# The experts' first layer in 32-column stationary tiles, in a fused attention and mixture-of-experts kernel

### What does this kernel compute?

```python
b, s, d = x.shape
t = x.reshape(-1, d)
logits = t @ switch_w + switch_b
route_prob = jax.nn.softmax(logits, axis=-1)
route_prob_max = jnp.max(route_prob, axis=-1)
routes = jnp.argmax(route_prob, axis=-1)
out = jnp.zeros_like(t)
for e in range(n_experts):                  # 8 experts
    h = jax.nn.gelu(t @ w1[e] + b1[e])      # w1[e]: 128 x 512, f32: the layer that the change touches
    y = h @ w2[e] + b2[e]                   # w2[e]: 512 x 128
    out = jnp.where((routes == e)[:, None], y, out)
out = out * route_prob_max[:, None]
```

### What was edited?

Each of the four matmuls of the first layer becomes four. Each takes 32 columns of the stationary block and writes 32 partitions of the same PSUM bank; the moving operand, the 128 tokens, is the same for all. The waits before and the signal behind the layer stay where they were.

```diff
                 for f in range(FT):
-                    i = pe.matmul(banks[2 + k % 2][:, f * P:f * P + P], w1j[k][:, f * P:f * P + P], tTj[k % 2][:, :],
-                                  start=True, stop=True)
+                    for c in range(0, P, 32):
+                        i = pe.matmul(banks[2 + k % 2][c:c + 32, f * P:f * P + P],
+                                      w1j[k][:, f * P + c:f * P + c + 32], tTj[k % 2][:, :], start=True, stop=True)
                 i.then_inc(s("h_ready"), 1)
```

### What did one profiled run look like?

One profiled execution on the slowest core, in us unless ns is written; L12 is line 12 of the kernel. 1 busy time (PEld: TensorE's weight loads), 2 busy tenths in 40 slices (PEclk: granted clock), 3 DMA queues, 4 the chain that ended last, 5 costly groups with the idle time before them and its releaser, 6 DMA issues.

```text
span 259.6 us, 5319 instructions
## 1 busy us (share of the span) xinstructions
PE 177.9 (69%) x1615; PEld 128.3 (49%) x1616; DVE 143.6 (55%) x542; ACT 134.9 (52%) x236; POOL 89.8 (35%) x158
## 2 busy tenths in 40 slices
PE   0160298906989898998795897676100599999991
PEld 0040043502445444454594896566100599999981
DVE  4684916108275482629468247875720267677670
ACT  2020449805698998989824422440040167666660
POOL 7037513005052442520060111204784034454453
PEclk9999999995899999999999599855555599999996
DMA  2607299991524609090000000001562343333100
GB/s 61 172 13 162 52 226 293 306 199 39 127 63 102 143 21 164 7 157 4 0 3 1 0 3 0 0 0 42 175 192 81 102 115 102 82 90 89 41 17 0
DMA packets 46165, 22.38 MB, mean 86 GB/s; under 512 B 36012, under 2 KB 43183, under 8 KB 46144
## 3 DMA queue, kind: packets, MB, share of 16 engines
q1 hardware_dynamic: 44064, 18.42, 31.2%
q0 software_dynamic: 1504, 3.17, 3.6%
q10 hardware_dynamic: 576, 0.53, 0.7%
HBM read 9.36 MB, written 4.81 MB: 55 GB/s over the span
## 4 chain that ended last, share of the span: by engine, by line
PE 37%; DVE 24%; SPq 12%; DMA 8%; POOL 8%; issue 7%; ACT 2%; DVEq 1%; POOLq 0%; ACTq 0%
PE psum L1367 8%; PE psum L1358 7%; POOL slots L507 6%; SPq L345 5%; PE psum L1150 5%; SPq L361 3%; DMA xin<-in_x 3%; DMA arena<-stackB 3%; PE psum L1162 3%; PE psum L1138 2%; PE psum L1238 2%; PE psum L1126 2%; DVE xh L782 1%; PE psum L1260 1%; DVE bn L735 1%
## 5 line engine op out<-in xcount | busy, mean ns | idle before, releaser
L540 ACT ACTIVATE arena<-psum 128x1024 f32<-128x1024 f32 x64 | 63.7, 1043 | 13.0 <-PE psum L1138 13.0
L1150 PE MATMUL psum<-arena,vaug 128*32 128x256 f32 x512 | 36.9, 408 | 0.6 <-ACT oT L558 0.6
L1138 PE MATMUL psum<-arena 64*128 64x256 bf16 x256 | 24.4, 290 | 17.0 <-DMA arena<-stackB 8.2
L517 POOL DMA_INDIRECT out<-arena x23 | 22.6, 982 | 34.7 <-DVE arena L1088 34.7
L1367 PE MATMUL psum<-w2s,hj 128*128 x184 | 25.7, 283 | 1.2 <-ACT hj L679 1.0
L1358 PE MATMUL psum<-tTj,w1j 128*128 128x128 f32 x184 | 25.7, 285 | 0.0
L1138 PEld LDWEIGHTS psum<-arena 64*128 64x128 bf16 x256 | 8.7, 97 | 33.4 <-issue 18.6
L1367 PEld LDWEIGHTS psum<-w2s,hj 128*128 128x128 f32 x184 | 22.3, 191 | 2.8 <-issue 2.3
L1358 PEld LDWEIGHTS psum<-tTj,w1j 128*128 128x128 f32 x184 | 23.6, 200 | 0.2
L507 POOL DMA_INDIRECT slots<-rec,pos x16 | 16.7, 1041 | 17.4 <-DVE pos L1008 12.8
L679 ACT ACTIVATE hj<-hpre 128x512 f32<-128x512 f32 x23 | 14.5, 630 | 15.0 <-DVE hpre L1077 12.5
(11 more groups left out here) (199 smaller groups left out, 363.3 us busy)
## 6 DMA issues: line engine op xcount, KB each, us to landing
arena<-slots SPq DMA_DIRECT2D x23, 129.0 KB
w1s<-in_w SPq DMA_DIRECT2D x1, 2048.0 KB, 18.3
xin<-in_x SPq DMA_DIRECT2D x1, 768.0 KB, 7.8
slots<-padrec SPq DMA_DIRECT2D x5, 129.0 KB, 3.7
slots<-padrec ACTq DMA_DIRECT2D x4, 129.0 KB, 3.5
b2b<-in_b SPq DMA_DIRECT2D x1, 512.0 KB, 5.4
out<-arena POOLq DMA_INDIRECT x23
xin<-in_x SPq DMA_DIRECT2D x1, 256.0 KB, 2.7
```

Source lines behind the costliest of these rows:

```text
L517: pool.indirect_dma_start(out_rows, bass.IndirectOffsetOnAxis(ap=recj[:, j, IDENT:].bitcast(I32), axis=0), oj[:, j, :], None, bounds_check ...
L540: act.activation(expo[j % 4][:, :, :, :].rearrange("p t e n -> p t (e n)"), lg_view(j % 2), ACT.Exp).then_inc(s("exp_ready"), 1)
L1138: i = pe.matmul(logit_banks[j % 2][e][:, t * N:t * N + N], keysT[p][rows, t, j, :], qrysT[p][rows, :, j, :], start=True, stop=True)
L1150: i = pe.matmul(pv_bank[32 * jj:32 * jj + 32, (g % 2) * N:(g % 2) * N + N], vaug[p][:, t, 4 * g + jj, :], expo[(2 * g + jj // 2) % 4][:, j ...
```

### How fast was the old version?

| what | value |
|---|---|
| median of 3 runs | 262.62 us (261.09 to 262.87) |
| the profiled execution's own time, and its span | 261.65 us, 259.6 us |
| busy: PE, weight loads, DVE, ACT, POOL | 177.9, 128.3, 143.6, 134.9, 89.8 us |
| first layer, L1358: matmul records, busy, mean of one | 184, 25.7 us, 285 ns |
| second layer, L1367: matmul records, busy, mean of one | 184, 25.7 us, 283 ns |
| share of the chain that ended last: L1367, L1358 | 8%, 7% |
| stretch 220 to 250 us: PE busy, granted clock | 29.63 us of 30, 1.00 |

### What happened to the run time?

The kernel now needs 3.7% more time.

The changed kernel takes 272.88 us (median of 4 runs, 272.23 to 274.46) against 262.19 us (median of 4 runs of the kernel before): the medians lie 10.7 us apart. The ratio over comparable runs is 1.0374, 95% interval 1.0296 to 1.0452, which is 9.8 us of 262.19. The trace of the changed kernel with its register read moved, used further on, is of a slow run (270.33 us where the median is 267.17), so only intervals at a granted clock of 1.00 are taken from it.

A forecast was written before the change was run, and what follows sets the result against it. The prediction took TensorE to bound the experts' stage: 0.88 us for the narrow layer plus 0.26 us of switches less 0.92 us gives +0.22 us a tile, times 23 about +5 us, so 267.5 us, range 262.5 to 276 us.

The forecast's parts named there:

- TensorE's loop sets the end: Experts' stage, 23 token tiles: TensorE runs without a break, so the first layer's change per tile reaches the end up to 23 times.
- The four partition groups overlap: First layer: 32 narrow records run in eight rounds of four at 0.11 us, 0.88 us against 0.92 us, no gain.
- The switches cost 0.26 us a tile: Each token tile switches into the narrow shape and out, losing 0.13 us each time, a loss read from the token attention.
- The sum of +5 us: Per tile in the experts' loop: 0.88 + 0.26 - 0.92 = +0.22 us, times 23 about +5 us.
- The way it could be more: First layer: handing out loads and matmuls limits short records to 0.044 us each, so the layer takes 1.4 us, +11 us.
- The strongest way to the faster side: First layer: switches hide beneath running matmuls and groups overlap fully, 0.88 us replaces 0.92 us, kernel about 261.7 us.

### Why was the prediction right in its direction and fell short in its size?

The main cause of the 3.7% is what the narrow matmuls do at the seam to the next layer. TensorE reads the next expert's number into a register between the two layers, and the second layer started no sooner than 0.85 us after that read began. With all four blocks narrow the read begins only 0.44 us before the last record of the first layer, where it began 0.74 to 1.10 us before it in the kernel before. So TensorE stands still: in one tile the second layer starts 0.48 us after the last narrow record. With that read alone moved to another place this fell to 0.21 us, and the kernel from 272.88 to 267.17 us (ratio to the kernel before 1.0134 in place of 1.0374). Between a half and two thirds of the loss hang on the read: 0.21 of 0.40 us a tile by the distance between transposes (2.47, 2.26 and 2.07 us for the change, the change with the read moved, and the kernel before), 2.4 of 3.7% by the times. The rest, 0.19 us a tile, stays with the read moved: it is mainly the two changes of tile shape in each tile, less the waits for ScalarE that they fill.

**TensorE's loop sets the end, so a loss per tile is paid some 22 times: right.** The distance between transposes grew by 0.40 us, which makes 8.8 us over 22 distances, and the medians lie 10.7 us apart (9.8 us by the ratio 1.0374). But the loop did not run without a break, as the prediction said: it took 2.07 us a tile on average and 1.90 without waits, and in 9 of 23 tiles the second layer started 0.14 us after the end of the gelu on ScalarE. A first loss on TensorE partly fills such waits and is not paid in full.

**The four partition groups overlap, and the layer gains nothing: right.** It was put at 0.88 us against 0.92. The 32 narrow records start within 0.80 us: four within 0.02 us, and the next four 0.11 us after them, as assumed. The busy time of the layer is 26.6 us where the full-width matmuls had 25.7. The Trainium skill, "TensorEngine Tiling (Array Packing)", Key Properties, says that different tiles can load weights and multiply in parallel; the trace agrees, as four times the records take no more time.

**The switches cost 0.26 us a tile, 0.13 us each: right in kind; 0.30 us by the records, 0.18 to 0.29 us on the path.** Measured by records, with two of the four blocks narrow: 0.10 us on the way in, and on the way out 0.10 us at the first full-width record and 0.10 us at the second, 0.30 us a pair. The same 0.21 us between first and second record stands in the kernel before behind waits for ScalarE, so that this last part belongs to any late start. A first pair of switches added 0.18 us to the distance between transposes (2.07 to 2.26 us, with two neighbouring blocks narrow), as it filled waits that were there before; a second pair among the same records added 0.29 us, and took the kernel from 268.92 to 275.63 us. The 0.13 us were read in the attention as one loss: there only about 0.09 us of them lie at the switch itself (112.03 to 112.23 us, where 0.11 is the pace), the rest behind the first of the four full-width records. The Trainium skill, "TensorEngine Tiling (Array Packing)", Key Properties, says that a change of the tiling mode drains TensorE. The trace shows a part of that: the first full-width record starts 0.21 us after the last narrow one, whose own record lasts 0.28 us.

**The sum of +5 us took every other seam to stay free: this step failed.** It put the second layer right behind the switch. But between the layers stand a read into a register and two waits, which the prediction had not listed. In the kernel before, the read began while seven or more records of 0.11 us were still to start, and little of it showed. Narrow records take 0.026 us each on average, and the read begins with less of the layer left. It is shown by a pair with the same records and as many switches: with the full-width blocks last, ahead of the read, 268.92 us (ratio 1.0208); with the narrow blocks last 275.78 us (1.0461); and the latter with the read moved away 267.8 us (1.0206). The missing term is 0.27 us a tile beside the switch (0.48 less 0.21) where it was read record by record, in the all-narrow kernel, and 0.21 us a tile on the path (2.47 less 2.26).

**The way it could be more, short records limited by how fast they are handed out at 0.044 us each, gave +11 us and came near the measured time by another way.** That is luck: the pace was 0.026 us, and the gap lies behind the records, not between them. The strongest way to the faster side asked that the switches hide beneath running matmuls; they do not.

One part stays open. The granted clock rose from 0.50 to 1.00 at about 207 us before and at about 211 us after, and the first three tiles took 1.5 us more. How much of that is the clock and how much the change was not separated. In the other kernels, too, the loop's first transpose starts anywhere between 202.96 and 206.88 us, though the code ahead of it is the same, so a difference of two times holds some of that as well.

That the read costs more behind 16 narrow records (0.65 us from the last one to the second layer) than behind 32 (0.48 us) has the same cause: with full-width blocks first and narrow ones last it begins 0.25 us before the last record, in the all-narrow kernel 0.44 us. Why it begins so late there is not shown.

### What carries over to other kernels?

Splitting the full-width stationary tiles into column groups gained nothing here (32 records in the time of 8), and each change between the shapes costs: here 0.10 us in and 0.20 us out by the records, so shapes are best kept together. Short instructions are a thin cover; before matmuls are split or made faster, look at what the engine's own stream does just behind them (register reads, branches, waits), and find out how much issued work is left when it starts: here a read needed 0.85 us or more. A releaser that the trace names is a candidate and not a finding: here it named VectorE, and most of the gap went when only a read on TensorE was moved. The register read itself stands in the trace, although the page does not count it as busy: asking for the line or the table that it reads shows it.

### What had not been expected of the hardware

- A read into a register of TensorE took 0.44 us at its place (0.65 us to the next layer with it, 0.21 us without) and 0.30 us of the path a tile (2.67 against 2.37 us between transposes), with blocks 2 and 3 narrow. The load itself lasts 0.30 us, and from its start to the next layer it was 0.85 to 1.04 us in the two kernels where it showed. Its place matters both ways: in the kernel of full-width tiles, moving it ahead of the transpose cost 1.0%, with idle time of 0.50 us in one tile. There it stands behind eight full-width records, and still shows, so full-width work ahead of it is no guarantee.
- A switch out of the narrow shape shows twice: the first full-width record is 0.10 us late, and the distance from it to the second is 0.21 us in place of 0.11. The second part comes without a switch too, behind a wait for ScalarE in the kernel before.
- Half the narrow records cost more than all of them: with blocks 2 and 3 narrow 275.78 us (ratio 1.0461), with blocks 0 and 2 narrow 275.63 us (1.0467), with all four 272.88 us (1.0374); the distances between transposes are 2.67, 2.55 and 2.47 us. What counts is how often the shape changes and what follows the last narrow record.
